# Partner rows of a field-pair product: copies through DRAM instead of selector matmuls

**Trace summary.** One profiled execution on the slowest core, in us unless ns is written; L12 is line 12 of the kernel. 1 busy time (PEld: TensorE's weight loads), 2 busy tenths in 40 slices (PEclk: granted clock), 3 DMA queues, 4 the chain that ended last, 5 costly groups with the idle time before them and its releaser, 6 DMA issues.

```text
span 267.6 us, 3691 instructions
## 1 busy us (share of the span) xinstructions
PE 228.8 (85%) x1306; PEld 196.1 (73%) x1306; DVE 181.8 (68%) x225; ACT 165.8 (62%) x260; POOL 137.2 (51%) x130
## 2 busy tenths in 40 slices
PE   1873457977948999999899999998999999879996
PEld 1853444755736788998777889876788998669994
DVE  3499958689824989767769985776988659552200
ACT  6922034564638889426998963389898157799122
POOL 4778778787777887787778778750000000000000
PEclk9996756899995999999999999999999999999999
DMA  6996000021121001111220021212001010210000
GB/s 185 272 369 210 6 10 7 5 30 19 21 31 23 12 5 21 18 18 19 28 35 9 8 29 11 27 15 32 8 0 23 4 25 0 33 19 0 2 0 0
DMA packets 25713, 10.63 MB, mean 40 GB/s; under 512 B 21880, under 2 KB 24536, under 8 KB 25487
## 3 DMA queue, kind: packets, MB, share of 16 engines
q1 hardware_dynamic: 21663, 9.36, 14.4%
q0 software_dynamic: 4032, 1.04, 4.3%
HBM read 7.82 MB, written 0.00 MB: 29 GB/s over the span
## 4 chain that ended last, share of the span: by engine, by line
POOL 51%; PE 23%; issue 15%; ACT 7%; DMA 2%; DVE 1%; POOLq 0%; ACTq 0%
POOL emb L350 51%; PE gz_ps L478 7%; ACT gram_sb L657 3%; PE x_ps L446 2%; PE x_ps L447 2%; PE x_ps L448 2%; PE sel_ps L427 1%; ACT prod_hi L657 1%; PE gz_ps L468 1%; ACT embT L657 1%; PE gz_ps L470 1%; PE gz_ps L469 1%; DMA emb<-tbl_dram,ids_sb 1%; DMA ids_sb<-ids_dram 1%; PE sel_ps L641 1%
## 5 line engine op out<-in xcount | busy, mean ns | idle before, releaser
L350 POOL DMA_INDIRECT emb<-tbl_dram,ids_sb x126 | 137.0, 1088 | 40.9 <-issue 38.1
L827 DVE TENSOR_TENSOR prod_lo<-prod,prod_hi 128x1024 fp32r<-128x1024 f32 x48 | 58.6, 1221 | 24.0 <-ACT prod_hi L657 23.6
L657 ACT ACTIVATE prod_hi<-prod 128x1024 fp32r<-128x1024 f32 x64 | 60.4, 946 | 17.4 <-DVE prod L853 16.6
L853 DVE TENSOR_TENSOR prod<-sel_ps,base_sb 128x1024 f32<-128x1024 f32 x48 | 58.4, 1219 | 9.8 <-PE sel_ps L427 7.6
L446 PE MATMUL x_ps<-prod_hi,w_hi 128*128 128x512 f32 x96 | 40.2, 419 | 5.0 <-DVE prod_lo L827 3.4
L657 ACT ACTIVATE gram_sb<-gz_ps 128x320 f32<-128x320 f32 x64 | 42.5, 772 | 2.6 <-PE gz_ps L470 2.6
L478 PEld LDWEIGHTS gz_ps<-gram_sb,w_sb 128*128 128x128 f32 x312 | 37.1, 192 | 2.7 <-ACT gram_sb L657 1.7
L447 PE MATMUL x_ps<-prod_lo,w_hi 128*128 128x512 f32 x96 | 38.8, 404 | 0.0
L448 PE MATMUL x_ps<-prod_hi,w_lo 128*128 128x512 f32 x96 | 38.3, 399 | 0.0
L478 PE MATMUL gz_ps<-gram_sb,w_sb 128*128 128x128 f32 x312 | 37.7, 276 | 0.5 <-ACT gram_sb L657 0.5
L427 PE MATMUL sel_ps<-embT,sel_r 78*128 78x512 f32 x96 | 33.2, 430 | 2.2 <-ACT embT L657 1.1
(11 more groups left out here) (120 smaller groups left out, 313.8 us busy)
## 6 DMA issues: line engine op xcount, KB each, us to landing
w_sb<-w_dram SPq DMA_DIRECT2D x1, 2496.0 KB, 15.9
e_diag<-e_rows SPq DMA_DIRECT2D x128, 19.5 KB
emb<-tbl_dram,ids_sb POOLq DMA_INDIRECT x126, 2.4
wt_sb<-wt_dram SPq DMA_DIRECT2D x2, 512.0 KB, 16.7
gram_sb<-tables_a_dram SPq DMA_DIRECT2D x1, 640.0 KB, 4.7
gram_sb<-tables_b_dram SPq DMA_DIRECT2D x1, 640.0 KB, 7.1
prod<-w0a_dram SPq DMA_DIRECT2D x1, 448.0 KB
prod<-w0b_dram SPq DMA_DIRECT2D x1, 448.0 KB
```

The lines of the kernel that those rows point to most:

```text
L350: pool.indirect_dma_start(emb[:, tile, f * D:(f + 1) * D], None, tables[f], bass.IndirectOffsetOnAxis(ap=ids_sb[:, tile * F + f:tile * F + ...
L657: return nc.scalar.activation(o, i, ACT.Copy)
L827: return nc.vector.tensor_tensor(o, whole, hi, ALU.subtract)
L853: nc.vector.tensor_tensor(prod[:, s, :, :], sel_ps[s % 2][:, :, :], base, ALU.mult).then_inc(mult_done, 1)
```

**Starting point.**

- median of 3 runs: 267.98 us (267.39 to 267.99)
- the profiled execution's own time: 269.44 us
- its span: 267.6 us
- TensorE busy: 228.8 us (85%)
- VectorE busy: 181.8 us (68%)
- ScalarE busy: 165.8 us (62%)
- GpSimd busy: 137.2 us (51%), its last gather landed at 179.7 us
- idle time of GpSimd between gathers: 40.9 us
- mean DMA rate: 40 GB/s, 10.63 MB
- first load, from issue to landing: 2.2 us
- first transposes of tile 0: 35.0 us

**Task.**

```python
e = jnp.stack([tbl_f[ids[:, f]] for f in range(39)], axis=1)      # 512 x 39 x 16
x, outs = e, []
for W in (W0, W1):                       # W0: 128 x (39*39), W1: 128 x (128*39)
    inter = (x[:, :, None, :] * e[:, None, :, :]).reshape(B, x.shape[1] * 39, 16)
    x = jnp.einsum('bid,hi->bhd', inter, W)
    outs.append(x.sum(axis=-1))
h = jnp.concatenate([jnp.concatenate(outs, axis=-1), dense_ctx], axis=1)
h = jnp.maximum(h @ W_top1 + b_top1, 0.0)
h = jnp.maximum(h @ W_top2 + b_top2, 0.0)
y = h @ W_top3
```

**Modification.** The partner and base rows no longer come from matmuls. `embT` holds single float32 values (39 partitions, no halves), each column of it is stored to a DRAM tensor, once in whole and once more for its first rows, and read back by DMAs whose source repeats: 117 partitions are 39 fields x 3 shifts, seven chunks cover the 20 shifts, and a chunk or base row of 117 x 2 KB is one DMA. The product is formed in place over the loaded rows, and the last step of a column has a whole chunk with three main matmuls instead of a packed remainder with one. All ten 1000-row fields are looked up by one-hot matmuls in every tile, in four batches, with ScalarE making the one-hots. Base copies and the split of the embeddings are gone, the low half of `e_rows` is made by VectorE, and the eviction of `gram` takes two groups at a time.

```diff
+SHIFTS = F // 2 + 1
+FAN = 3
+ROWS = FAN * F
+CHUNKS = -(-SHIFTS // FAN)
...
+LATER = [(t, f) for t in range(1, TILES) for f in range(NA)]
+BATCH = 8
...
+            def store(tile, c):
+
+                if c == 0:
+                    sp.wait_ge(embT_done, count(tile, 3, 3))
+                    sp.wait_ge(t_free, t_count(tile, ("emb", 0)))
+                row = embT[:, c, :, :, :].rearrange("p g d k -> p (g d k)")
+                sp.dma_start(e_dram[tile, 0:F, c, :], row).then_inc(stored[c], 16)
+                sp.dma_start(e_dram[tile, F:E_ROWS, c, :], row[0:AGAIN, :]).then_inc(stored[c], 16)
+
+            def fan_out(to, k, shift):
+
+                tile, c = divmod(k, COLS)
+                first = ((tile * E_ROWS + (shift or 0)) * COLS + c) * N
+                step = 0 if shift is None else COLS * N
+                return sp.dma_start(to, bass.AP(e_dram, first, [[COLS * N, F], [step, FAN], [1, N]]))
+
+            def load_base(k):
+
+                if k >= 2:
+                    sp.wait_ge(mult_done, STEPS * (k - 1))
+                sp.wait_ge(stored[k % COLS], 32 * (k // COLS + 1))
+                fan_out(base_sb[0:ROWS, k % 2, :], k, None).then_inc(base_in[k % 2], 16)
+
+            def load(k, s):
+
+                if s == 0:
+                    sp.wait_ge(stored[k % COLS], 32 * (k // COLS + 1))
+                if k >= 2:
+                    sp.wait_ge(lo_done, STEPS * (k - 2) + s + 1)
+                elif k == 1 and s == 0:
+                    sp.wait_ge(w0_ready, 1)
+                for chunk in range(2 * s, min(2 * s + 2, CHUNKS)):
+                    fan_out(prod[0:ROWS, k % 2, chunk, :], k, FAN * chunk).then_inc(loaded[k % 2][s], 16)
+
+            def diagonal(tile, c):
+
+                if tile == 0 and c == 0:
+                    sp.wait_ge(diag_ready, COLS)
+                sp.wait_ge(t_free, t_count(tile, ("tr", c)))
+                for g in range(GB):
+                    rows = slice(g, P, GB)
+                    sp.dma_start(e_diag[c][rows, :, :, g, 0:F].bitcast(F32),
+                                 e_rows[rows, c, :, :, :]).then_inc(diag_in[c], 16)
+
+            def first_two(tile):
+
+                k = tile * COLS
+                store(tile, 0)
+                store(tile, 1)
+                load_base(k)
+                for s in range(STEPS):
+                    load(k, s)
+                store(tile, 2)
+                store(tile, 3)
+                load_base(k + 1)
+                for s in range(STEPS):
+                    load(k + 1, s)
+
+            first_two(0)
+            for t in range(TILES):
+                k = t * COLS
+                for s in range(STEPS):
+                    load(k + 2, s)
+                load_base(k + 2)
+                load(k + 3, 0)
+                load(k + 3, 1)
+                diagonal(t, 0)
+                load(k + 3, 2)
+                diagonal(t, 1)
+                load(k + 3, 3)
+                load_base(k + 3)
+                diagonal(t, 2)
+                diagonal(t, 3)
+                if t < TILES - 1:
+                    first_two(t + 1)
...
             def main(tile, n):
...
+                for k in range(2 * s, min(2 * s + 2, CHUNKS)):
+                    hi, lo = prod_hi[0:ROWS, k, :], prod_lo[0:ROWS, k, :]
+                    nc.tensor.matmul(x1_ps, w0_hi[0:ROWS, k, :], hi, start=(k == 0), stop=False)
+                    nc.tensor.matmul(x1_ps, w0_hi[0:ROWS, k, :], lo, start=False, stop=False)
+                    mm = nc.tensor.matmul(x1_ps, w0_lo[0:ROWS, k, :], hi, start=False, stop=(k == CHUNKS - 1))
...
             def multiply(tile, n):
                 c, s = divmod(n, STEPS)
+                k = tile * COLS + c
+                turn = k // 2 + 1
+                chunks = list(range(2 * s, min(2 * s + 2, CHUNKS)))
+                dve.wait_ge(loaded[k % 2][s], 16 * len(chunks) * turn)
                 if s == 0:
+                    dve.wait_ge(base_in[k % 2], 16 * turn)
+                base = base_sb[0:ROWS, k % 2, :].unsqueeze(1).to_broadcast([ROWS, len(chunks), N])
+                both = prod[0:ROWS, k % 2, chunks[0]:chunks[-1] + 1, :]
+                nc.vector.tensor_tensor(both, both, base, ALU.mult).then_inc(mult_done, 1)
```

More of the change, by code:

```diff
@@ L17 @@
 TILES = B // P
-CB = 512 // D
+N = 512
+CB = N // D
 COLS = P // CB
@@ L37 @@
 SMALL = NA + NB
-LATE = 4
+LATER = [(t, f) for t in range(1, TILES) for f in range(NA)]
+BATCH = 8
+BATCHES = [LATER[i:i + BATCH] for i in range(0, len(LATER), BATCH)]
 B_ROW = 32
@@ L41 @@
 WA, WB = SPAN_A * D, SPAN_B * D
-PART_ENDS = [SMALL, SMALL + 11, F]
-PARTS = len(PART_ENDS)
-LAST = STEPS - 1
+ROWS_IN_B = 80
 E = B - P
 LROWS = 96
[L47 to L82, removed]
@@ L85, in t_uses, with pieces @@
[L85 to L94, removed]
+MARKS = 2 + SPAN_B + 2
+def pieces(batch):
+    out = []
+    for k, (t, f) in enumerate(batch):
+        if out and out[-1][0] == t:
+            out[-1][3] += 1
+        else:
+            out.append([t, f, k, 1])
+    return out
@@ L95, with gathered, looked_up_fields @@
+def gathered(tile):
+    if tile == 0:
+        return 4
+    ends = [t for batch in BATCHES for t, _, _, _ in pieces(batch)]
+    return 4 + len(ends) - ends[::-1].index(tile)
+def looked_up_fields(tile):
+    return range(SMALL if tile == 0 else NA, F)
+T_FIRST = [("emb", 0), ("xT", 0), ("tr", 0), ("tr", 1), ("tr", 2), ("xT", 1), ("tr", 3)]
+T_LATER = [("emb", 0), ("xT", -2), ("xT", -1)] + T_FIRST[1:]
+T_END = [("xT", -2), ("xT", -1)]
 BEGIN = -5
 END = 6
-Z_BEGIN, Z_STEPS = 4, 5
+Z_BEGIN, Z_STEPS = 4, 6
@@ L108, in count, with t_count, build @@
     return tile * per_tile + k
-def t_count(tile, use):
+def t_count(tile, turn):
     if tile == 0:
-        return T_FIRST.index(use) + 1
+        return T_FIRST.index(turn) + 1
     before = (tile - 1) * len(T_LATER) + len(T_FIRST)
[L116 to L133, removed]
+    turns = T_END if tile == TILES else T_LATER
+    return before + turns.index(turn) + 1
+def build(nc, ids, keys, tables_a, tables_b, marks, dense3, ident, ones_col, w0a, w0b, w1, wt1, wt1d3, wt2, wt3, b1, b2, tables, out):
     ctx = ExitStack()
@@ L221, in build @@
         h2_late = x1_sb[:, 1, 0:2 * P].rearrange("p (k n) -> p k n", n=P)
[L224 to L238, removed]
+        first_pair = ps("first_pair", [P, 2, N])
+        pairs = [first_pair, ps("second_pair", [P, 2, N])]
+        rest_ps = ps("rest_ps", [P, 2, N])
+        x1_pss = [ps("x1_ps", [P, N])[:, :], rest_ps[:, 0, :]]
+        z_ps = rest_ps[:, 1, :]
+        t_ps = ps("t_ps", [P, N])
+        emb_ps = [first_pair[0:F, 0, :], first_pair[0:F, 1, :], t_ps[0:F, :], z_ps[0:F, :]]
+        h1_ps = [x1_pss[0][:, 0:E], x1_pss[1][:, 0:E], t_ps[:, 0:E], z_ps[:, 0:E]]
+        h2_ps = [x1_pss[0][:, 0:E], x1_pss[1][:, 0:E]]
+        y_ps = t_ps[0:1, :]
+        h1_late_ps, h2_late_ps = pairs[1][:, 0, :], pairs[1][:, 1, 0:M2]
         ids_in = sem("ids_in")
-        consts_in = sem("consts_in")
-        w1_in = sem("w1_in")
-        tower_in = sem("tower_in")
         keys_in = sem("keys_in")
@@ L247, in build @@
         small_b_in = sem("small_b_in")
-        looked_up = [[sem(f"looked_up{t}_{p}") for p in range(PARTS)] for t in range(TILES)]
+        w0_in = sem("w0_in")
+        dense_in = sem("dense_in")
+        w1_in = sem("w1_in")
+        tower_in = sem("tower_in")
+        looked_up = [sem(f"looked_up{t}") for t in range(TILES)]
         rows_ready = sem("rows_ready")
@@ L321, in _ @@
             sp.dma_start(b2_sb[:, :], b2).then_inc(tower_in, 16)
-            sp.wait_ge(diag_ready, COLS)
-            def diagonals(tile):
-                for c in range(-1 if tile > 0 else 0, 0 if tile == TILES else COLS - 1):
-                    sp.wait_ge(t_free, t_count(tile, ("tr", c)))
-                    for g in range(GB):
-                        rows = slice(g * D, (g + 1) * D)
-                        sp.dma_start(e_diag[c % COLS][rows, :, :, g, 0:F].bitcast(F32),
-                                     e_rows[rows, c % 2, :, :].rearrange("p n (s f) -> p n s f", s=2),
-                                     ).then_inc(diag_in[c % COLS], 16)
@@ L374, in transpose_emb @@
             def transpose_emb(tile, q):
                 if q == 0:
[L377 to L380 removed]
+                    pe.wait_ge(looked_up[tile], 16 * len(looked_up_fields(tile)))
+                    pe.wait_ge(small_done, gathered(tile))
+                    if tile > 0:
+                        pe.wait_ge(g_taken, count(tile, 2 * COLS, 1 - 2 * COLS))
@@ L381, in transpose_emb @@
                 if q == 2:
                     t_turn(tile, ("emb", 0))
-                if q == 3 and tile > 0:
-                    pe.wait_ge(embT_done, count(tile, 3, 1))
+                if q == 3 and tile > 1:
+                    pe.wait_ge(z_taken, 2 * (tile - 1))
+                rows = emb[:, tile, :].rearrange("p (f d) -> p f d", d=D)
                 for k in range(4):
```

(126 more changed lines are left out.)

485 lines of the change are left out of this document (215 added, 270 removed).

**Outcome.** Change in run time: +31.6%.

The changed kernel takes 352.6 us (median of 4 runs, 351.91 to 354.4) against 267.85 us of the kernel before on the same chips: a ratio of 1.316, with a 95% interval of 1.311 to 1.321. The forecast was 257 us.

What follows compares the result with a forecast made beforehand. The prediction took TensorE (47 to 49 us) and GpSimd's gathers to fill each 49 to 50 us tile. From 268 us: +5 store and reload, +0 lookups, -12 three periods, -4 last tile, giving 257 us, range 243 to 274.

Steps and rivals of the forecast that it cites:

- The step that failed: Fan-out loads and stores per tile: 7.7 MB at 369 GB/s, 21 us that hides; about 0.41 us to issue a plain load.
- The forecast's period: Each tile: about 19 us to the seventh step, 21 us of diagonal copies, 5 us for store and load; about 45 us.
- The 19 us: Each tile's time to the seventh of 16 steps, before which the diagonal copies can't begin: about 19 us.
- The rival in the forecast: In-order queue shared with diagonal copies, rings with gathers: issuing backs up, periods 51 us, 276 us in all; slower 0.25.
- The gains that were counted: TensorE per tile: 11 us removed, 3 us added; GpSimd 41 us; three periods 4 us shorter each, last tile 4 us.
- The start: Before tile 0's first product: store and reload add 5 us; added lookups end about when its transposes begin, +0.

**Why the forecast of 257 us was wrong.**

**The main cause: the fan-out loads.** These are the loads that read the stored embeddings back onto 117 partitions. The kernel takes 352.6 us, and with them left out after the second column, and all else kept (stores, diagonal copies, one-hot lookups, arithmetic), 282.9 us: 70 us of the 85 us lost go with 14 columns' loads of 1.9 MB each and the waits for them. The other 15 us are the later first product: in that run it came at 55.3 us, before at 41.0. From one tile's first product to the next the three periods sum to 145.9 us before, 205.9 us after and 144.8 us without the loads; the last tile, first to last product, takes 43.1, 55.6 and 42.8 us. Of the 82.5 us between the profiled spans before and after, 60.0 are the three periods, 12.5 the last tile and 9.4 the later start; the rest is 0.6.

**The step that failed: what a load costs.** The forecast took 7.7 MB per tile (the loads alone; the stores add 0.5 MB) at the 369 GB/s of the kernel's first loads, 21 us that "hides", and about 0.4 us of issue per load. The largest of those first loads has 19.5 KB per partition. The fan-outs have 117 rows of 2 KB: they moved at 176 GB/s in tile 2, took 0.84 us each to issue alone and 1.2 us in a burst, and landed 8 to 9 us later. It is not the bytes alone: with rows of 1 KB from the third column on, the rate fell to 101 GB/s and the kernel still took 339.1 us. It goes by the rows and by how they are spread: with 39 rows in place of 117, again from the third column on, the kernel took 310.0 us, with 96 rows 321.8 us.

The packets show the spread. A load of 39 fields x 3 shifts has 130 packets, 117 rows and 13 completions; one of 32 fields x 3 has 96 and 16. By 16 DMA engines, nine rows fall to each of 13 in the one, six to each of 16 in the other. The Trainium skill, "DMA: Bandwidth & Descriptors", in the section "Why a DMA increments its semaphore by 16 and not by 1", says that a DMA runs on the largest number of engines up to 16 that divides the slowest dimension of both of its sides. By that rule 39 and 117 give 13, and 32 and 96 give 16; the packets agree. Among these loads the issue time goes with it: a load between copies took 0.82 to 0.86 us at 13 (with 1 KB rows and with 39 rows too), 0.57 to 0.60 us at 16. Why is not shown; a store of 39 rows took only 0.33 us to issue. From the DMA engines' busy shares with and without the loads, a load of 117 rows takes about 1.0 us of each of its 13 engines and one of 96 rows about 0.74 us of each of 16 (estimates), where the bursts went at 1.2 and 0.95 us per load. So for full rows most of the 1.2 us is engine time; with rows of 1 KB it is about 0.7 of 1.13 us, and what makes up the rest stays open.

**What a slow load did to a tile.** The forecast's period was 5 us for store and load, 19 us of arithmetic to the first diagonal copy, 21 us of copies: 45 us. Tile 2 measured 9.3, 32.3 and 24.9 us: 66.5 us. The 19 us were right as arithmetic (20.3 us without loads); what came in their place is that VectorE waits for rows: its idle time in front of the multiply is 97.2 us in all, against 9.8 us. The copies were right too, 0.64 us each, and are shown not to be the cause by themselves: with one of eight left, the kernel took 332.1 us, 20 of the 85 us less. They matter in sequence, because the last column's base load and the next tile's stores stand behind them on the same queue. With loads of 39 rows, leaving out seven of eight copies won 18 us, from 310.0 to 292.0.

**The order on the queue.** Each of a tile's third and fourth columns has its base load behind the product loads, so that the first product of a column waits for the whole column. With the base load of a column issued ahead of its product loads the kernel took 329.6 us. That is 23 us, in part the same time as above, since it only lets VectorE work while the rest of the rows arrive.

**The rival in the forecast** (issuing backs up on the in-order queue, 276 us) named the right place and was far too small: it added 6 us to a period of 45 us where 24 us came (68.6 us on average).

**The gains that were counted were not there either.** The forecast took 11 us less the added 3 us of matmuls off a tile, and shorter gathers, for three periods shorter by 4 us and a last tile shorter by 4 us. With the loads left out the period was 48.3 us, against 48.6 us before, and the last tile took 42.8 us against 43.1. TensorE's busy time from one first product to the next fell from 46.7 us to 43.8, by 3 us and not by 8. The gathers were out of the way: the last was issued by 160.6 us, 39 us before the last tile's first product. The chain of work that ended last tells what took their place. Before, from 88.8 to 186.9 us, it is 70 us of gathers and 20 us between them; with the loads left out, from 103.4 to 200.1 us, it is 59 us of TensorE and 23 us of ScalarE, with no gather and no DMA on it. So once the gathers no longer held the tiles, TensorE and the ScalarE work between its matmuls held them, at nearly the same period.

**The start.** The added one-hot work was hidden as forecast (first transposes at 35.7 us against 35.0). The first product came at 50.4 us instead of 41.0: 9.4 us where 5 us were forecast, because store and load take 10.5 us from the first store (39.93) to the product; in the other runs, which change nothing ahead of it, it came at 52.1 to 57.8 us, and why it varies is not shown.

**Moving the copies elsewhere** does not help as it stands: issued by ScalarE they left the sync engine's queue, and the kernel took 349.9 us, since the 2.5 us for four copies came in front of ScalarE's splits, and VectorE's waits for these rose from 14.9 to 47.8 us. The Trainium skill says in "DMA: Bandwidth & Descriptors", section "Issuing engines are not separate DMA queues", that issuing from several engines saves only the time of issuing. This run agrees that nothing else was won, and here that time was only passed on.

**What to carry to other kernels.**

Price a DMA by its rows and by its spread over the DMA engines, from a row of the profile with the same row length and number of rows; here a rate read from loads with long rows was twice what loads of 2 KB rows reached. Where a queue is fed in order, write down what stands behind what for a whole period, and take for each load its landing time behind the burst in front of it, not alone. Before replacing work of an engine that is 95% busy, look whether the others leave room beside it, and follow the chain of work and not only the busy times: here the removal, with its costly loads left out, won 0.3 us of a period of 48.6.

**What the runs showed of the hardware that was not expected.**

- Halving the row from 2 KB to 1 KB at 117 rows lowered the engine time of the loads by 30% only ((0.353 x 335.5 - 0.190 x 281.1) x 16 = 1040 us against 1487 us for 112 loads) and the rate from 176 to 101 GB/s. These engine times, and the per-row times above, are estimates from the pages' shares.
- The issue time of a load between the copies on the sync engine's queue stayed at 0.82 to 0.86 us for 117 rows of 2 KB, 117 rows of 1 KB and 39 rows of 2 KB, and fell to 0.57 to 0.60 us for 96 rows, which by their packets use 16 engines instead of 13. It does not go by the rows alone either: a store of 39 rows took 0.33 us to issue.
- A load that reads back 117 rows took 4.15 us from issue to landing with nothing but small copies in front of it, one of 96 rows 3.4 to 4.1 us, and one of 39 rows 2.8 us; the first plain load of the kernel took 2.2 us.
